# Output stage of an attention and FFN block: the LayerNorm root before the high part of O, the low part behind a tile

## The edit

ScalarE's list becomes `root(n)` then `hi(n+2)`. VectorE no longer does `lo(n+2)` at the end of chunk n but one tile later: behind the residual and statistics of the first tile of chunk n+1. All operations and their number stay.

```diff
             for n in range(NCH):
+                root(n)
                 if n + 2 < NCH:
                     hi(n + 2)
-                root(n)
...
                     op = dve.bn_stats(ST[:, t, :], X1[u][:, t, :])
+                    if t == 0 and n and n + 1 < NCH:
+                        lo(n + 1)
                 op.then_inc(chain, 1)
...
                 dve.tensor_copy(K.rs2[:, TT * n:TT * (n + 1)], RS[u][:, :]).then_inc(kept, 1)
-                if n + 2 < NCH:
-                    lo(n + 2)
```

## The program it belongs to

```python
out = jnp.einsum('bhqk,bhkd->bhqd', attn, vh)
out = out.transpose(0, 2, 1, 3).reshape(B, N, C)
return out @ Wo + bo
...
x = x + _L0_xattn_ref(_layernorm(x, axis=-1), ctx_1024, ...)
x = x + _L0_ffn_ref(_layernorm(x, axis=-1), ...)
```

## Baseline

| | |
|---|---|
| time, median of 3 (us) | 1153.02 (1149.35 to 1153.77) |
| profiled execution: time, span (us) | 1152.52, 1150.7 |
| PE busy (us, share of span) | 1055.0 (92%) |
| DVE busy | 751.8 (65%) |
| ACT busy | 511.7 (44%) |
| POOL busy | 639.5 (56%) |

### One profiled run, no edit

How to read it: one execution, slowest core, us unless ns; L and a number is a source line. 1 busy time by engine, 2 the same in 40 slices (tenths; PEclk the granted TensorE clock), 3 DMA queues, 4 the chain that set the end, 5 groups by cost and what they waited for, 6 DMA issues and landing times. The chain is left out here.

```text
span 1150.7 us, 18228 instructions
## 1 busy us (share of the span) xinstructions
PE 1055.0 (92%) x6550; PEld 708.0 (62%) x6550; DVE 751.8 (65%) x1351; ACT 511.7 (44%) x882; POOL 639.5 (56%) x347
## 2 busy tenths in 40 slices
PE   5999999999629989999999999899985799999898
PEld 4888888888516656666666666457764344444343
DVE  5665456654319657777777777335978487777785
ACT  3322223222102657766676667661101455554553
POOL 3434454344440979999999999654754112100373
PEclk8999999999955999999999999899998799999899
DMA  5987777856699896867888773448997454100876
GB/s 203 319 257 231 224 279 256 271 170 196 208 175 191 177 225 154 188 154 174 182 180 192 166 157 110 117 129 239 308 276 182 118 200 148 36 1 1 326 240 220
DMA packets 129619, 218.08 MB, mean 190 GB/s; under 512 B 29320, under 2 KB 55688, under 8 KB 128330
## 3 DMA queue, kind: packets, MB, share of 16 engines
q1 hardware_dynamic: 129546, 217.12, 68.4%
HBM read 134.76 MB, written 77.74 MB: 185 GB/s over the span
## 5 line engine op out<-in xcount | busy, mean ns | idle before, releaser
L780 ACT ACTIVATE a_probs<-a_banks 128x512 f32<-128x512 f32 (+2 forms) x512 | 233.7, 535 | 130.9 <-PE a_banks L996 105.3
L713 POOL TENSOR_TENSOR a_pair_sums<-a_probs,a_probs 128x2048 f32<-128x2048 f32 x48 | 222.0, 4625 | 67.0 <-ACT a_probs L780 58.9
L855 DVE TENSOR_REDUCE a_max<-a_banks 128x2 f32<-128x512 f32 x192 | 123.1, 685 | 54.4 <-PE a_banks L967 54.1
L996 PE MATMUL a_banks<-a_queries,a_keys 97*128 97x512 f32 x384 | 146.7, 426 | 10.7 <-ACT a_probs L780 6.6
L967 PE MATMUL a_banks<-a_keys,a_queries 96*128 96x256 f32 x384 | 85.7, 318 | 33.1 <-DMA a_queries<-q_split 33.1
L972 PE MATMUL a_banks<-a_keys,a_queries 96*128 96x512 f32 (+1 forms) x256 | 114.9, 463 | 0.0
L851 DVE CUSTOM_DVE_ANT_0 a_masked_scores<-a_banks,kept_mask 128x384 f32<-128x384 f32 (+1 forms) x128 | 79.5, 621 | 49.4 <-PE a_banks L972 49.1
L855 DVE TENSOR_REDUCE a_max_parts<-a_banks 128x1 f32<-128x512 f32 x128 | 87.9, 687 | 24.8 <-PE a_banks L972 20.9
L967 PEld LDWEIGHTS a_banks<-a_keys,a_queries 96*128 96x128 f32 x384 | 69.9, 204 | 55.0 <-DMA a_queries<-q_split 33.8
L1369 POOL TENSOR_TENSOR d_out<-d_out,f_x 128x512 f32<-128x512 f32 x28 | 42.6, 1548 | 96.6 <-DVE d_out L1397 96.6
L225 POOL TENSOR_SCALAR p_x<-p_x,p_neg_mean,p_rstd 128x512 f32<-128x512 f32 x32 | 28.2, 895 | 121.8 <-DVE p_rstd L330 121.8
(11 more groups left out here) (173 smaller groups left out, 2207.2 us busy)
## 6 DMA issues: line engine op xcount, KB each, us to landing
a_keys<-k_split SPq DMA_DIRECT2D x48, 512.0 KB, 8.2
a_queries<-q_split SPq DMA_DIRECT2D x48, 512.0 KB, 14.3
f_x<-x_scratch SPq DMA_DIRECT2D x14, 1024.0 KB, 7.8
p_c<-in_ctx_dram SPq DMA_DIRECT2D x8, 1024.0 KB, 8.8
p_x<-in_x_dram SPq DMA_DIRECT2D x8, 1024.0 KB, 10.9
v_scratch<-p_v_stage SPq DMA_DIRECT2D x16, 512.0 KB, 9.1
k_split<-p_stage_hi SPq DMA_DIRECT2D x16, 512.0 KB, 4.2
k_split<-p_stage_lo SPq DMA_DIRECT2D x16, 512.0 KB, 5.3
```

The source lines that it names most:

```text
L713: pool.tensor_tensor(PP[u % 2], PR[2 * c % 4], PR[(2 * c + 1) % 4], ALU.add).then_inc(paired, 1)
L780: act.activation(PR[kt % 4][:, j, 0:w], STB[:, n % NST, 0:w], ACT.Exp, scale=SCALE).then_inc(edone, 1)
L855: dve.tensor_reduce(out, src, AX.X, ALU.max).then_inc(wfree, 1)
L996: op = pe.matmul(out.rearrange("p (c t) -> p c t", t=SIT), keys, q, start=True, stop=True)
```

## Measured

New time over old: 0.9971, so close to no change.

The changed kernel takes 1147.84 us (median of 20 runs, 1144.83 to 1152.56), the kernel before 1152.22 us over 20 runs of the same comparison (1148.33 to 1155.14, and one slow run of 1344.15 that is not in the ratio). The ratio is 0.9971 (95% interval 0.9959 to 0.9983): faster by about 3.3 us, with 2.0 and 4.7 us as the ends of the interval, where some 8 were forecast. The medians are 4.4 us apart.

The account below looks back on a forecast made before the run. VectorE, waiting in a ring for ScalarE's root, was taken to bound the output stage. Gains of 4.7, 1.27 and 2.5 us made about 8.4 us, less a little for overlapping transfers: 1145 us, range 1141 to 1150.

Parts of the forecast that it names:

- the ring: Output stage: norm, divide, hi, root, reciprocal, norm wait in a circle; root needing only the variance opens it, leaving 0.27 us waits.
- the first three chunks: Behind chunk 0: about 2.7 us at the low part, 1.3 for a finished tile, 0.7 at the next root: 4.7 us.
- chunk 3: Output stage, chunk 3: adds 1.27 us, so its statistics are ready about 5.9 us earlier.
- the turn of the first FFN weights: SyncE's queue: the weight transpose, 14.25 us long and holding the last O's load, starts and ends about 5.9 us earlier.
- transfers that overlap: Closing deduction: a little taken off the summed gain of about 8.4 us because transfers now overlap.
- the last 2.5 us: Last lo waits for its hi with reciprocal steps (1.2 us) and one tile (about 1.3 us) already done: 2.5 us more.
- a wait for the root of 8.27 us: VectorE behind chunk 0: root comes early, but the third O's hi still ends at 791.1 us; 4.7 us won.
- one of 7.26 us: VectorE's wait near the last O: becomes a wait of the last lo for its hi, 2.5 us won.
- the forecast of 8.4 us: Whole output stage: about 5.9 us through chunk 3 plus 2.5 us at the last O, before the overlap deduction.
- TensorE's wait for the low parts: Output stage: TensorE waits 12.6 us for low parts of O, so VectorE feeds it, itself waiting for ScalarE's root.
- the time would rise to 1161 us: Rival: each hi behind the root, each lo behind a tile; 1.4 us later in six chunks, nothing regained; slower 0.03.
- only 2.5 us would be won if the last load landed no earlier: Rival at the last O's load: landing no earlier, only some 2.5 us won, 1150.5 us; no separate chance given.

## Afterwards

### Why the prediction was right about the ring and wrong in its size

**The change made the kernel faster, by 3.3 us and not by 8, because most of the waiting that it takes away was waiting for late transfers, which the new order hands on to other instructions.** With a quarter of the output stage's transfers left out (one row of reciprocals loaded where 32 were) and nothing else altered, the unchanged kernel waited 7.8 us for the root instead of 21.0 and took 1139.45 us, where the full one measured beside it took 1151.78 us. The changed kernel with the same transfers left out took 1135.37 us instead of 1147.84 us. Leaving them out is worth some 12 us to either; the change, 3 to 5, with these transfers or without.

Places in the stage are counted below from the start of VectorE's second low part of O, and the stage ends with the scale of the FFN's input: 122.3 us before, 119.2 us in the trace of the change.

**Right: the ring.** The forecast saw that norm, product of O, high part, root and reciprocal waited for each other in a circle, and that the root ahead of the high part opens it. VectorE's waits for the root fell from 21.0 to 2.2 us, each to 0.27 us as forecast. Only that half of the change wins: with the root moved and the low part left in its place the kernel took 1147.32 us, the same as the whole change (1147.84 us).

**Right: the first three chunks.** 4.7 us were forecast behind chunk 0, and at the reciprocal of chunk 1 the trace shows 4.9 us. Of the 2.7 us at the third low part 1.28 us are the load of ScalarE's table for the root (ACT_TABLE_LOAD), which stood between the high part and the root at 791.16 us before and ran while ScalarE was idle, at 773.21 us, after. VectorE's new stall of 3.95 us in chunk 0, behind GpSimd's product, cost next to nothing, since the next low part (792.15 us) could not start before its high part ended at 791.97 us.

**Slightly wrong: chunk 3.** Its shorter wait for the root was to add 1.27 us and so make 5.9. It added none: a small operation stood still for 1.2 us behind GpSimd's product, and the gain stayed at 4.9 us.

**Wrong, and the step that failed: the turn of the first FFN weights, a DMA transpose ahead of the load of the last O in SyncE's queue, was to start and end 5.9 us earlier, and the last O was to come that much earlier.** In the trace of the change the turn started 4.9 us earlier and ended 1.8 us earlier, as it held the queue for 17.43 us instead of 14.25 us, and the product of the last O began 1.9 us earlier. The gain of 4.9 us was down to 1.9, and these 3.0 us are the largest part of the 5.3 us by which the stage's gain of 3.1 us falls short of 8.4 (1.0 is missing from chunk 3, and 1.3 from the last part below). A transfer was taken as a thing of fixed length behind its issue, and less than half a microsecond was taken off for transfers that overlap. It was in a line: from 800 to 870 us the DMA share was 1.09 before and 1.11 after, and with a quarter of the traffic left out the same turn took 10.2 us and 10.5 us.

The earlier issue alone does not make the turn longer. With the low part left in its place the turn was issued 4.0 us earlier and held the queue for 13.98 us; with GpSimd's product in four pieces it was issued 5.1 us earlier and held it for 14.77 us. In these two traces the last O gained 4.6 and 5.0 us and the stage took 116.6 and 115.3 us, nearer to the forecast, yet over all their runs these kernels were no faster than the change (1147.32 and 1146.59 us). So one execution shows 3.0 us lost at this step; how much it lost in the mean stays open.

That the turn stood ahead in the queue was not the whole matter: with both turns issued a chunk later the load of the last O went out 15.8 us sooner than with the change alone and was used 6.7 us sooner, and the kernel took 1144.68 us; the kernel before with the same move took 1149.89 us. By the ratios each wins about 2.5 us by it, with 2 us on either side, too coarse to say whether the change is worth more without the turn ahead.

**Wrong: the last 2.5 us.** The reciprocal steps (1.2 us) and one tile (1.3 us) were to be done while VectorE waits for the last high part. The steps were, by 857.5 us. The tile was not: its x, whose load was issued at 851.34 us, was there 14 us later, so the tile started at 865.29 us, the high part ended at 865.46 us, and the low part came 1.2 us behind that, at 866.62 us. About half of the 2.5 us came: the gain was 1.9 us at the end of the last high part and 3.1 us at the end of the stage.

**Overcounted from the start.** The forecast took 4.7 us out of a wait for the root of 8.27 us, 1.27 us out of one of 1.54 us, and 2.5 us out of one of 7.26 us. Most of the two long ones was a late O, which held the product, which held the high part, which held the root. With that quarter of the transfers left out the eight waits of the kernel before summed to 7.8 us, of which 5.6 us can go; the stage then fell by 5.1 us with the change (about 4 us by the times, with some 0.4% on either side). That is what opening the ring is worth where loads are on time, and the forecast of 8.4 us was above even that. TensorE's wait for the low parts, from which the forecast started, was the loads' too: 12.6 us before, 12.1 us after, and 1.5 us in the kernel before with those transfers left out.

**The forecast's own rivals.** That the time would rise to 1161 us, with each low part later and nothing regained, did not happen: TensorE waited no longer than before. That only 2.5 us would be won if the last load landed no earlier came nearest: it was used 1.9 us earlier in the trace of the change, and 3.1 us were won.

**The stalls behind GpSimd: seen, and not shown to be a cause.** VectorE's small operations lost 9.3 us to GpSimd's products in the changed kernel, against 1.7 us before, and this was the strongest rival. The two long ones lay where VectorE would have waited anyway: the next high part is made from the same product and ended at 791.97 and 846.48 us, and VectorE took its low part at 792.15 and 846.70 us, 0.2 us later. With the turns a chunk later the stalls were as long (4.35, 3.25 and 3.02 us), in a stage of 112.1 us. With the product split into four pieces no stall cost more than 1.1 us, and the time stayed (1146.59 us). With a quarter of the traffic left out they vanished by themselves. What the kernel would take with no such stall and all its transfers was not tried. Nor did a run show by itself how the missing 5 us divide: the account by steps is that of one execution of the change.

### What to carry to other kernels

Before a wait is counted as won, follow what releases its releaser: a wait for ScalarE that waits for GpSimd that waits for a load is a load's wait, and reordering hands it to the next instruction. Where the DMA share of a stretch is at 1, an earlier issue need not be an earlier landing (15.8 us sooner in the queue was 6.7 us sooner in use); do not price such a gain by the time at which the load is issued alone. In such a stretch the cheap test is to leave out part of the traffic in both kernels and see which of their waits go. And where the runs of a kernel spread over several microseconds, a stage read from one trace can be off by as much: three traces with the root first gave 115.3, 116.6 and 119.2 us at times that were alike.

### What the runs showed of the hardware

A VectorE operation of 0.16 us on two inputs in SBUF stood still while a GpSimd product ran, and ended 0.02 us behind it (4.11 us to 790.04 for 790.02 us; 4.31 us to 844.55 for 844.53 us); one of 0.17 us on one input with a scalar did the same (1.37 us to 827.59 for 827.57 us). The reciprocal started inside the product took its usual 0.18 us. The Trainium skill, "SBUF — State Buffer", section "Who interferes with whom", says that a VectorE instruction with two SBUF inputs contends with a GpSimd instruction that reads SBUF, and that one in a mode of two ports does too, where whoever issues first holds the shared ports for its whole instruction and the other fully blocks. The traces agree for the operations on two tiles, which stood until the product ended, and in the pieces of a quarter, where the longest stall took 1.24 us; that the operations with a scalar ran in a mode of two ports no run shows.

How long the turn of the first weight matrix holds the queue of its issuer depends on the other traffic: 10.20 and 10.46 us with a quarter of it left out, 13.98, 14.25, 14.77 and 17.43 us with all of it and the turn in its old place. That it would vary by so much was not expected. The Trainium skill, "DMA: Bandwidth & Descriptors", section "Issuing engines are not separate DMA queues", says that DMAs end up on the same 16 DMA engines and interleave, whichever engine started them. Here SyncE issues those of the stage; that the load of the last O took 20.3 us from issue to use among other transfers and 11.2 us behind the turn agrees with the interleaving.
